# Decay rows spread over the partitions by DMA instead of by matmul, with the PSUM banks reassigned

**Trace summary.** One profiled execution on the slowest core, in us unless ns is written; L12 is line 12 of the kernel. 1 busy time (PEld: TensorE's weight loads), 2 busy tenths in 40 slices (PEclk: granted clock), 3 DMA queues, 4 the chain that ended last, 5 costly groups with the idle time before them and its releaser, 6 DMA issues. The chain is left out here.

```text
span 3218.4 us, 55416 instructions
## 1 busy us (share of the span) xinstructions
PE 3125.1 (97%) x19320; PEld 2670.9 (83%) x19320; DVE 2251.5 (70%) x4300; ACT 1703.1 (53%) x3515; POOL 256.5 (8%) x260
## 2 busy tenths in 40 slices
PE   5999999999999999999967999999999999999999
PEld 5888888888888888888736888898888889888888
DVE  5898889888889888898866545554554555555454
ACT  4777777777777777777752322332333233233323
POOL 0111011011011110110100000000000000000000
PEclk9999999999999999999988999999999999999999
DMA  2010010010010100100041110111011011101100
GB/s 81 22 39 32 28 40 26 33 40 27 33 39 20 40 27 33 40 26 33 27 147 53 53 53 29 49 52 45 33 52 52 29 49 52 52 30 49 52 29 24
DMA packets 53585, 134.27 MB, mean 42 GB/s; under 512 B 8000, under 2 KB 8384, under 8 KB 52432
## 3 DMA queue, kind: packets, MB, share of 16 engines
q1 hardware_dynamic: 53472, 133.10, 11.6%
HBM read 82.75 MB, written 50.33 MB: 41 GB/s over the span
## 5 line engine op out<-in xcount | busy, mean ns | idle before, releaser
L1432 PE MATMUL q<-x2T_hi,fc 128*128 128x256 f32 x2048 | 519.2, 287 | 1.7 <-DVE zl L1594 1.0
L1433 PE MATMUL q<-x2T_lo,fc 128*128 128x256 f32 x2048 | 507.7, 281 | 0.0
L1444 PE MATMUL q<-proj,r_hi 128*128 128x512 f32 x1024 | 407.1, 398 | 0.0
L1444 PE MATMUL q<-proj,r_lo 128*128 128x512 f32 x1024 | 404.9, 395 | 0.0
L884 DVE SCALAR_TENSOR_TENSOR acc<-raw,cw,acc 128x256 f32<-128x256 f32 x960 | 393.3, 478 | 10.6 <-ACT acc L656 8.1
L109 PE MATMUL ps_x<-xnT_hi,w_hi 128*128 128x256 f32 x1280 | 392.7, 307 | 1.4 <-DVE xnT_lo L825 1.4
L1432 PEld LDWEIGHTS q<-x2T_hi,fc 128*128 128x128 f32 x2048 | 387.9, 189 | 2.4 <-DVE zl L1594 1.4
L1433 PEld LDWEIGHTS q<-x2T_lo,fc 128*128 128x128 f32 x2048 | 388.3, 190 | 0.0
L109 PE MATMUL ps_x<-xnT_hi,w_lo 128*128 128x256 f32 x1280 | 360.1, 281 | 0.0
L109 PE MATMUL ps_x<-xnT_lo,w_hi 128*128 128x256 f32 x1280 | 359.8, 281 | 0.0
L1490 ACT ACTIVATE x2T_hi<-q 128x512 fp32r<-128x512 f32 x64 | 34.9, 596 | 565.1 <-PE q L1413 565.1
(11 more groups left out here) (180 smaller groups left out, 6553.7 us busy)
## 6 DMA issues: line engine op xcount, KB each, us to landing
gated_dram<-y SPq DMA_DIRECT2D x64, 512.0 KB, 2.7
y_in<-gated_dram SPq DMA_DIRECT2D x32, 1024.0 KB, 6.1
x_in<-x_dram SPq DMA_DIRECT2D x32, 512.0 KB, 4.0
x<-x_dram SPq DMA_DIRECT2D x32, 512.0 KB, 3.7
out_dram<-o_buf SPq DMA_DIRECT2D x64, 256.0 KB, 2.1
w_raw<-w_in_dram SPq DMA_DIRECT2D x4, 1160.0 KB, 8.8
fc_src<-w_fc_dram SPq DMA_DIRECT2D x4, 1024.0 KB, 7.6
proj_src<-w_proj_dram SPq DMA_DIRECT2D x4, 1024.0 KB, 16.1
```

What stands on the lines that cost most here:

```text
L1432: pe.matmul(dst, w, xnT_hi[:, k, :], start=(k == 0), stop=False)
L1433: pe.matmul(dst, w, xnT_lo[:, k, :], start=False, stop=False)
L1444: ins = pe.matmul(ps_d[c][:, :], t[:, f, c * P:(c + 1) * P], proj[:, f, :], start=(f == 0 and t is r_hi), stop=(f == MF - 1 and t is r_lo))
```

**Timings so far.**

- time, median of 3 runs: 3217.44 us (3215.88 to 3221.57)
- span of the profiled execution: 3218.4 us
- busy share of the span: TensorE 97%, VectorE 70%, ScalarE 53%, GpSimd 8%
- the 512 broadcast matmuls, first to last start: 72.8 to 1610.8 us (phase 1)
- units in the stretch 800 to 1088 us: 6
- the chain that ended last: TensorE 46%, VectorE 1% of the span

**Task.**

```python
xc = x.reshape(b, c, CHUNK, h, p)
a = dtc * A
A_cs = jnp.cumsum(a, axis=2)
Lmat = jnp.exp(A_cs[:, :, :, None, :] - A_cs[:, :, None, :, :])
Lmat = jnp.where(causal[None, None, :, :, None], Lmat, 0.0)
CB = jnp.einsum('bcin,bcjn->bcij', Cc, Bc)
scores = CB[..., None] * Lmat * dtc[:, :, None, :, :]
y = jnp.einsum('bcijh,bcjhp->bcihp', scores, xc)
decay_end = jnp.exp(A_cs[:, :, -1:, :] - A_cs)
states = jnp.einsum('bcjh,bcjn,bcjhp->bchpn', dtc * decay_end, Bc, xc)
...
y = y + jnp.einsum('bcin,bchpn->bcihp', Cc, prevs) * jnp.exp(A_cs)[..., None]
```

**Modification.** The broadcast matmuls go. VectorE copies the 16 rows of cumulated decay to SBUF (`acs_row`), the sync engine's queue stores them in a DRAM scratch (16 KB) and loads them back for each of the two chunks, laid over all 128 partitions (1 MB), straight into `e_buf`; ScalarE's Relu then works in place on `e_buf`, four heads at a time, followed by the Exp. The two freed PSUM banks go to a second `ps_i` and to a bank of its own for C.B (`ps_c`). VectorE's mask takes eight heads at a time instead of four. The order of ScalarE's work moves: for each quad of chunk 0 Relu and Exp come first and then one `raw_copy`, and the Relus of chunk 1 move beside its Exps.

```diff
-        sel = sb("sel", [48, HEADS], F32R)
-        acsT = sb("acsT", [48, 2, TOK], F32R)
+        acs_row = sb("acs_row", [HEADS, 2, TOK])
...
-        ps_b = [ps(f"ps_b{i}") for i in range(2)]
         ps_y = [ps(f"ps_y{i}") for i in range(2)]
-        ps_i = ps("ps_i")
+        ps_i = [ps(f"ps_i{i}") for i in range(2)]
+        ps_c = ps("ps_c")
...
-        cum_step = sig("cum_step", 4)
+        cum_step = sig("cum_step", 2)
+        row_ready = sig("row_ready", 1)
+        row_stored = sig("row_stored", 16)
+        bc_loaded = [sig(f"bc_loaded{c}", 16) for c in range(CH)]
...
+                def store(u, c):
+                    wait(sp, y_ready, u, c + 1)
+                    sp.dma_start(yg_v[u.b, u.it, c], y[:, c, :]).then_inc(y_stored[c].sem, 16)
+
+                def spread_rows(u):
+                    if not u.exists():
+                        return
+                    wait(sp, row_ready, u, 1)
+                    for c in range(CH):
+                        wait(sp, bc_loaded[c], u.back(2), 16)
+                    sp.dma_start(acs_d[u.b].rearrange("c h i -> h c i"),
+                                 acs_row[:, u.b, :].rearrange("h (c i) -> h c i", c=CH)
+                                 ).then_inc(row_stored.sem, 16)
+                    wait(sp, row_stored, u, 16)
+                    for c in range(CH):
+                        wait(sp, intra_ps, u.back(1), (c + 1) * NQ)
+                        sp.dma_start(e_buf[:, c].rearrange("p q h i -> p (q h i)"),
+                                     acs_d[u.b, c].rearrange("h i -> (h i)").partition_broadcast(P)
+                                     ).then_inc(bc_loaded[c].sem, 16)
+
                 def step(u):
                     load(u.ahead(2))
-                    for c in range(CH):
-                        wait(sp, y_ready, u, c + 1)
-                        sp.dma_start(yg_v[u.b, u.it, c], y[:, c, :]).then_inc(y_stored[c].sem, 16)
-
+                    store(u, 0)
+                    spread_rows(u.ahead(1))
+                    store(u, 1)
+
+                spread_rows(Unit(0, 0))
...
                 def y_bank(c, i):
-                    return ps_y[(c * 5 + i) % 2]
+                    return ps_y[(i - 1) % 2]
...
-                    wait(pe, st_added, u, G2 * c - 1)
+                    wait(pe, cbm_ready, u, c)
                     s = slice(c * P, (c + 1) * P)
-                    pe.matmul(y_bank(c, 0)[:, 0:P], bcT[:, u.b, 0, s], bcT[:, u.b, 1, s],
+                    pe.matmul(ps_c[:, 0:P], bcT[:, u.b, 0, s], bcT[:, u.b, 1, s],
                               start=True, stop=True).then_inc(cb_ps.sem, 1)
-
-                def broadcast(u, pair):
-
-                    if not u.exists():
-                        return
-
-                    wait(pe, seg_ready, u, pair - 1)
-                    if pair == 0:
-                        wait(pe, cum_ready, u, 1)
-                    for h in range(2):
-                        head = 2 * pair + h
-                        ins = pe.matmul(ps_b[pair % 2][:, h * TOK:(h + 1) * TOK],
-                                        sel[:, head:head + 1].to_broadcast([48, P]),
-                                        acsT[:, u.b, :], start=True, stop=True)
-                    ins.then_inc(bc_ps.sem, 1)
...
-                    if g == 1:
-                        wait(pe, cbm_ready, u, c + 1)
...
-                        wait(pe, y_intra, u, G2 * c + q // 2)
+                        wait(pe, y_intra, u, G2 * c + q // 2 - 1)
                     if q == 0:
                         wait(pe, xdt_ready, u, c + 1)
-                    wait(pe, s_ready, u, c * NQ + q + 1)
+                    wait(pe, s_ready, u, c * G2 + q // 2 + 1)
                     for h in range(QUAD):
                         hh = q * QUAD + h
                         o = (hh % 8) * HD
-                        ins = pe.matmul(ps_i[:, o:o + HD], e_buf[:, c, q, h, :],
+                        ins = pe.matmul(ps_i[q // 2][:, o:o + HD], e_buf[:, c, q, h, :],
...
                     next_x(0)
-                    broadcast(u, 2)
-                    broadcast(u, 3)
                     next_x(1)
-                    broadcast(u, 4)
                     next_x(2)
-                    broadcast(u, 5)
                     off_diagonal(u, 0, 0)
                     next_x(3)
-                    broadcast(u, 6)
                     off_diagonal(u, 0, 1)
                     intra(u, 0, 0)
                     intra(u, 0, 1)
-                    broadcast(u, 7)
...
-                    broadcast(n, 0)
-                    broadcast(n, 1)
...
-                def decay_exponent(u, pair):
-
-
-                    if not u.exists():
-                        return
-                    q = pair // 2
-                    wait(act, bc_ps, u, pair + 1)
-
-                    wait(act, intra_ps, u.back(1), NQ + q + 1)
-                    for h in range(2):
-                        head = 2 * pair + h
-                        for c in range(CH):
-                            o = h * TOK + c * P
-                            ins = act.activation(e_buf[:, c, q, head % QUAD, :],
-                                                 ps_b[pair % 2][:, o:o + P], ACT.Relu,
-                                                 bias=cum[:, u.b, 0, c, head:head + 1], scale=-1.0)
-                    ins.then_inc(seg_ready.sem, 1)
-
                 def decay_exp(u, c, q):
-                    if not u.exists():
-                        return
-                    wait(act, seg_ready, u, 2 * q + 2)
+
+                    if q == 0:
+                        wait(act, bc_loaded[c], u, 16)
+                        wait(act, cum_ready, u, 1)
+                    for h in range(QUAD):
+                        head = q * QUAD + h
+                        ins = act.activation(e_buf[:, c, q, h, :], e_buf[:, c, q, h, :], ACT.Relu,
+                                             bias=cum[:, u.b, 0, c, head:head + 1], scale=-1.0)
+                    ins.then_inc(gap_ready.sem, 1)
+                    wait(act, gap_ready, u, c * NQ + q + 1)
                     act.activation(e_buf[:, c, q], e_buf[:, c, q], ACT.Exp, scale=-1.0
...
-                    if more:
-                        raw_copy(n, 0)
-                    decay_exponent(u, 2)
-                    decay_exponent(u, 3)
-                    decay_exp(u, 0, 1)
-                    if more:
-                        raw_copy(n, 1)
-                    decay_exponent(u, 4)
-                    if more:
-                        raw_copy(n, 2)
-                    decay_exponent(u, 5)
-                    decay_exp(u, 0, 2)
-                    decay_exponent(u, 6)
-                    if more:
-                        raw_copy(n, 3)
-                    decay_exponent(u, 7)
-                    decay_exp(u, 0, 3)
+                    for q in range(NQ):
+                        decay_exp(u, 0, q)
+                        if more:
+                            raw_copy(n, q)
...
-                        decay_exponent(n, 0)
-                        decay_exponent(n, 1)
-                        decay_exp(n, 0, 0)
...
+                    dve.tensor_copy(acs_row[:, b, :], accT).then_inc(row_ready.sem, 1)
                     dve.tensor_copy(cum[:, b, 0], acs).then_inc(cum_step.sem, 1)
-                    dve.tensor_copy(acsT[0:HEADS, b, :], accT).then_inc(cum_step.sem, 1)
                     dve.tensor_copy(cum[:, b, 2], tot).then_inc(cum_step.sem, 1)
                     wait(dve, cum_step, u, 1)
                     dve.tensor_tensor(cum[:, b, 1], tot, cum[:, b, 0], ALU.subtract
-                                      ).then_inc(cum_step.sem, 1)
-                    wait(dve, cum_step, u, 2)
-                    dve.tensor_tensor(acsT[32:32 + HEADS, b, :], accT, acsT[0:HEADS, b, :].bitcast(F32),
-                                      ALU.subtract).then_inc(cum_ready.sem, 1)
+                                      ).then_inc(cum_ready.sem, 1)
...
-                def mask(u, c, q):
-                    wait(dve, e_ready, u, c * NQ + q + 1)
-                    if q == 0:
+                def mask(u, c, g):
+
+                    wait(dve, e_ready, u, c * NQ + 2 * g + 2)
+                    if g == 0:
                         wait(dve, cbm_ready, u, c + 1)
-                    e = e_buf[:, c, q]
-                    dve.tensor_tensor(e, e, cbm[:, c:c + 1, :].to_broadcast([P, QUAD, P]), ALU.mult
+                    e = e_buf[:, c, 2 * g:2 * g + 2].rearrange("p q h i -> p (q h) i")
+                    dve.tensor_tensor(e, e, cbm[:, c:c + 1, :].to_broadcast([P, 2 * QUAD, P]), ALU.mult
...
                     scale_inputs(u, 0)
+                    next_conv(0)
                     mask(u, 0, 0)
-                    next_conv(0)
-                    mask(u, 0, 1)
                     next_conv(1)
                     from_state(u, 0, 0)
                     next_conv(2)
                     from_state(u, 0, 1)
```

(45 more changed lines are left out.)

**Effect.** The kernel now needs 2.7% less time.

| | before | after |
|---|---|---|
| time, median | 3216.82 us | 3129.57 us |
| ratio | | 0.9729 [0.9715, 0.9743] |
| span of the profiled execution | 3218.4 us | 3128.2 us |
| TensorE, VectorE, ScalarE busy | 97%, 70%, 53% | 96%, 71%, 55% |

The kernel became 87 us faster (2.7%); 3180 us with a gain of 37 us had been forecast. The time lies inside the range, but the gain is 2.4 times the one forecast.

What follows compares the result with a forecast made beforehand. TensorE was taken to bound the first phase, VectorE next. Of at most 95 us gross, some 1.5 us a unit, 45 us in all, would be left, less 5 us for first loads: 3180 us, range 3115 to 3265.

Steps and rivals of the forecast that it cites:

- The broadcasts cost about 3.0 us a unit: First phase, TensorE: sixteen broadcast matmuls a unit cost about 3.0 us, so at most 95 us gross gain over 32 units.
- The new chain makes TensorE wait about 2 us a unit: Between cumulation and decay: the third projection waits for its bank, losing about 2 of the 3 us gained.
- The chain was put at 9 us up to the Relu: Row copy, small store of 2.7 us or less, 1 MB load of 6.1 us: together about 9 us.
- to come free after 14 us and to be wanted after 12: Third projection's bank: freed about 14 us after the cumulation's end, wanted by TensorE without broadcasts about 12 us after.
- the forecast took off 1.5: First phase: of the 3 us a unit gained, some 1.5 us were expected to be left, 45 us in all.
- 9, 2 and 1.4 us: New chain's terms: copy, store and load 9 us; four Relus and one Exp 2 us; raw copy and taps 1.4 us.
- VectorE is busy for 45 us and a unit can't fall much below 44.5: First phase, next limit: VectorE busy some 45 of 48 us, relieved by only about 0.7, so a unit stays near 44.5.
- 5 us for the first unit's uncovered loads: Start of the kernel: the first unit's loads are not hidden, which takes 5 us off the total gain.

**Why the gain was larger than forecast.**

**The main cause.** Two things had to come together for the 87 us, and each was shown by itself. TensorE lost sixteen broadcast matmuls a unit: with sixteen idle matmuls of the same shape put back into the changed kernel it took 3235.0 us, so the whole gain was gone. And VectorE lost a second stall for code at each turn of its loop, because fourteen instructions fewer stand ahead of the loop, counted in the traces' records of VectorE (its body is 19 shorter besides): with fourteen idle memsets put there the otherwise unaltered change took 3187.6 us, so the same change is worth only 30 us with the loop at its old place. Neither alone gives the gain. The kernel before with only VectorE's loop moved took 3210.6 us, with only the broadcasts left out 3177.9 us, and with both 3127.1 us, about what the whole change gives (3129.6 us). The two are not made up alike: with the loop moved by twenty instructions both stalls are gone, in the changed kernel one is left.

Why a stall of VectorE costs so much is seen in TensorE's clock. In the change with the loop at its old place TensorE waited for VectorE at each turn and its granted clock then fell to 0.50 (1.2 GHz) for a few microseconds, 13 times between 100 and 1500 us; in the changed kernel it stayed at 1.00 (2.4 GHz). An estimate from the mean clocks of the two runs, 0.979 and 0.989: at most some 30 of the 58 us between them went that way. The kernel before with only the broadcasts left out had 0.980, and 0.987 once its loop was moved too.

**That the stall is a wait for code** is read from the trace. Starts of the instruction queue's packets (8,192 bytes each), and the start of the VectorE instruction behind each hole, in us:

```
kernel before        packet 1059.59 -> VectorE goes on 1061.65   (2.06 later)
kernel before        packet 1063.81 -> VectorE goes on 1065.64   (1.83 later)
changed kernel       packet 1002.08 -> VectorE goes on 1004.14   (2.06 later)
changed, moved back  packet 1038.28 -> VectorE goes on 1040.34   (2.06 later)
changed, moved back  packet 1041.55 -> VectorE goes on 1043.43   (1.88 later)
```

It would fit these times if the loop of the kernel before began so near the end of a block of code that after the jump only the masking of C.B ran before the next block was needed, while in the changed kernel the first block holds enough work to cover the second; where the blocks end is not shown. With the twenty memsets in the kernel before, with or without its broadcasts, the trace has no packet of that queue from 300 to 1300 us, where it had 51. The Trainium skill, in "Runtime: NRT & Kernel Launch", section "Instruction fetch mechanics", says that a taken branch whose target isn't in the window already loaded forces a fetch and an instruction stall; the trace agrees, with 2.06 us from packet to restart. The same page of the Trainium skill speaks of blocks of 16 KiB, where the packets of this queue have 8,192 bytes.

**The broadcasts cost about 3.0 us a unit: right.** The unit became 2.9 us shorter. With the idle matmuls put back 105 us were lost, 3.3 us for each of 32 units.

**The new chain makes TensorE wait about 2 us a unit: wrong, and this is the step that made the forecast too small.** The chain was put at 9 us up to the Relu, from a store of 2.7 us and a load of 6.1. It took 7.0 us: the 16 KB store landed in 1.4 us, and the first Relu began 4.9 us after the first chunk's load was issued (995.17 to 1000.10). Counted from the end of the cumulation (989.69 and 1.7 us), the bank of the third projection was to come free after 14 us and to be wanted after 12; it came free after 12.1 us, at 1003.45, and was wanted after 12.9, at 1004.24, so nothing was lost there. TensorE's matmuls never waited for ScalarE's taps between 100 and 1500 us; all their waits together grew from 8.6 to 24.9 us, about half a microsecond a unit, where the forecast took off 1.5. The sum was loose as well: 9, 2 and 1.4 us give 12.4 and not 14, and the time at which TensorE wants the bank comes to 11.2 and not 12, so that the forecast's own terms make the wait 1.2 us.

The mechanism is real, only its size was off: with the store done twice the chain became 1.4 us longer and the kernel took 3172.3 us, 43 us more. So the chain has very little room. The loss, 1.35 us a unit, is larger than the 0.6 us that 0.8 us of room at the bank would leave of 1.4. VectorE's hole at the turn of the loop grew with it, from 44.9 to 62.3 us in 13 turns; the two were not taken apart. The Trainium skill's "DMA: Bandwidth & Descriptors", section "Anatomy of one DMA — SWDGE (gpsimd) path", puts the fixed cost of one DMA issued from GpSimd at about 2.0 us; the 1.4 us of this small store, issued from the sync engine, is less, and the measurement decides.

**VectorE is busy for 45 us and a unit can't fall much below 44.5: right as a busy time, but not the limit.** VectorE was busy for 90% of a unit before, 44 us. The estimate of the limit left the code stalls out, which the trace before showed as 43.8 and 26.5 us of "issue" in 13 turns. With the broadcasts left out and VectorE's work unaltered, a unit took 47.8 us, and TensorE waited for VectorE; with the loop moved as well it took (1508.6 - 74.3) / 31 = 46.3 us. Had the change left VectorE's loop at its old place, 3187.6 us would have come out, close to the 3180 forecast, but by luck, for the stall's sake and not the chain's. And without the 1.5 us a unit for the chain the forecast would have been near 3217 - 95 + 5 = 3127 us; that this is close to the measured 3129.6 us would have been luck too, since VectorE's second stall had to go for it.

**5 us for the first unit's uncovered loads: about 1 us.** The first unit's Relu waited 2.55 us for its load, where later units waited 1.5 us (44.2 us in 30), and the span outside the 31 steps did not grow.

```profile
74.94 1.28 ACT L688 ACTIVATE e_buf<-e_buf,cum 128x128 f32<-128x128 f32 x4 [2.55 <-DMA e_buf<-acs_dram]
```

**The rest of the change.** The second accumulator bank is worth nothing: with one bank the kernel took 3128.6 us. The wider masks and the dropped subtraction take work from VectorE. With the broadcasts left out, these two, the order on VectorE and an earlier copy of `b_tok`, all without any DMA, the kernel took 3101.5 us. This is 28 us less than the whole change; the trace of the change shows VectorE's one hole at each turn of the loop longer, 44.9 us in 13 turns instead of 26.9, but what of the 28 us comes from that and what from the chain stays open. C.B's own bank was not tried alone.

**What to carry to other kernels.**

When two engines run close together, taking work from one moves the pace to the other: read the waits of both, and add to the second engine's work the holes that the profile calls "issue", above all where they come once for each turn of a loop. Look at the granted clock of both runs too: here a stall of VectorE of 2.9 us a turn made TensorE wait, its clock fell to the lower level behind that wait, and 58 us were lost in all. Where a change alters the number of instructions ahead of a loop or in it, try the kernel with a few idle instructions ahead of the loop before the change is praised or blamed; here that alone was worth between 7 and 58 us. A chain of store and load through DRAM can stay hidden, but its room is found by lengthening it: 1.4 us more cost 1.35 us a unit.

**What the runs showed of the hardware that was not expected.**

A loop's place in its engine's code decided up to 1.8% of the kernel's time (3187.6 against 3129.6 us), and in the kernel before, with the loop twenty places further on, both stalls vanished. Part of that price was TensorE's clock, which fell to 0.50 after TensorE had waited for the stalled VectorE.

The new loads also seem to hold up the code. In the changed kernel VectorE ran out at 1000.74 us and the packet started at 1002.08, while the DMA engines were almost full with the loads of `e_buf`; in the kernel before VectorE ran out at 1059.43 with the engines nearly idle, and the packet started at 1059.59. The stretches, the changed kernel's and then one of the kernel before (busy time by engine, granted clock, DMA share, GB/s):

```profile
1001.00:1002.00 1.00, 1.00 (x11) 1.00 (x10) 0.00 (x0) 0.97 (x4) 1.00 (x1) 1.00 0.98 414
```

```profile
1059.00:1060.00 1.00, 1.00 (x10) 1.00 (x10) 0.43 (x1) 0.90 (x2) 0.00 (x0) 1.00 0.02 8
```

With the store done twice, which moves the loads, the hole grew to 4.8 us a turn (62.3 us in 13). In the kernel before without broadcasts but with VectorE's part of the change, which has no such loads and also one hole a turn, it was 2.1 us (26.9 us in 13). No run took the loads away and kept the rest of the changed kernel, so this stays a reading of the traces.
